# Where the query-side products of the second cross attention stand in a decoder's step loop

**Trace summary.** One profiled execution on the slowest core, in us unless ns is written; L12 is line 12 of the kernel. 1 busy time (PEld: TensorE's weight loads), 2 busy tenths in 40 slices (PEclk: granted clock), 3 DMA queues, 4 the chain that ended last, 5 costly groups with the idle time before them and its releaser, 6 DMA issues. The chain is left out here.

```text
span 902.7 us, 13680 instructions; the slowest of 8 cores (891.7 to 902.7 us)
## 1 busy us (share of the span) xinstructions
PE 761.1 (84%) x4862; PEld 688.4 (76%) x4862; DVE 534.7 (59%) x1316; ACT 443.5 (49%) x885; POOL 224.3 (25%) x153
## 2 busy tenths in 40 slices
PE   0699999835899999998446489999999999999967
PEld 0588888725798989896333278788999999999855
DVE  5647888746364655554356457566665666656544
ACT  1555777526465656443210355555655565454430
POOL 0567887316322314000030211100230131000000
PEclk9899999965799999999778599999999999999978
DMA  8005676243230301000222100001020011120030
GB/s 225 21 18 162 166 220 204 91 108 120 105 101 26 106 1 58 1 1 1 73 67 71 41 24 12 1 1 74 32 80 22 1 58 48 35 60 1 1 93 13
DMA packets 41067, 57.40 MB, mean 64 GB/s; under 512 B 3748, under 2 KB 33832, under 8 KB 41000
## 3 DMA queue, kind: packets, MB, share of 16 engines
q1 hardware_dynamic: 41000, 56.52, 21.5%
HBM read 52.06 MB, written 4.46 MB: 63 GB/s over the span
## 5 line engine op out<-in xcount | busy, mean ns | idle before, releaser
L1475 PE MATMUL banks<-NA,TH 128*128 128x384 f32 (+1 forms) x416 | 122.7, 363 | 0.0
L1561 ACT ACTIVATE TH<-banks 128x512 fp32r<-128x512 f32 (+1 forms) x128 | 66.4, 519 | 80.4 <-PE banks L1461 80.3
L1476 PE MATMUL banks<-NA,TL 128*128 128x192 f32 (+1 forms) x416 | 103.9, 250 | 0.0
L1667 DVE TENSOR_TENSOR TL<-banks,TH 128x512 fp32r<-128x512 f32 (+1 forms) x128 | 74.6, 585 | 23.2 <-ACT TH L1561 22.8
L1476 PEld LDWEIGHTS banks<-NA,TL 128*128 128x128 f32 (+1 forms) x416 | 79.5, 191 | 0.0
L1475 PEld LDWEIGHTS banks<-NA,TH 128*128 128x128 f32 (+1 forms) x416 | 78.1, 188 | 1.1
L1607 ACT ACTIVATE PR<-banks,mneg 128x804 f32<-128x804 f32 x64 | 59.2, 930 | 38.1 <-DVE mneg L1706 38.1
L1085 PE MATMUL banks<-NA,TH 128*128 128x384 f32 (+2 forms) x260 | 77.3, 365 | 0.0
L1461 PE MATMUL banks<-ident,PR 128*128 128x128 f32 (+1 forms) x416 | 66.9, 274 | 2.0 <-DVE TL L1667 1.3
L1086 PE MATMUL banks<-NA,TL 128*128 128x192 f32 (+2 forms) x260 | 65.9, 253 | 0.0
L1671 DVE TENSOR_REDUCE mx<-banks 128x2 f32<-128x804 f32 x64 | 63.0, 985 | 1.6 <-PE banks L1453 1.6
(11 more groups left out here) (340 smaller groups left out, 2008.8 us busy)
## 6 DMA issues: line engine op xcount, KB each, us to landing
first<-in_w_in SPq DMA_DIRECT2D x16, 512.0 KB, 5.1
second<-in_w_out1T SPq DMA_DIRECT2D x16, 512.0 KB, 6.9
raw_in<-in_ctxA SPq DMA_DIRECT2D x6, 804.0 KB, 5.6
raw_in<-in_ctxC SPq DMA_DIRECT2D x6, 804.0 KB, 5.7
we<-wep SPq DMA_DIRECT2D x16, 256.0 KB, 5.9
NA<-we SPq DMA_DIRECT2D x16, 256.0 KB, 6.0
raw_in<-in_ctxN SPq DMA_DIRECT2D x6, 672.0 KB, 4.1
raw_in<-in_ctxN SPq DMA_DIRECT2D x6, 576.0 KB, 3.8
```

The costliest lines, as they stand in the source:

```text
L1475: pe.matmul(J[:, 0:2 * CC], TH[0:k, t * P:(t + 1) * P], NA[0:k, v % 2, t, :], start=(t == 0), stop=False)
L1476: last = pe.matmul(J[:, 0:CC], TL[0:k, t * P:(t + 1) * P], NA[0:k, v % 2, t, 0:CC], start=False, stop=(t == KT - 1))
L1561: act.activation(TH[0:k, t0 * P:t1 * P], TB[i % 2][0:k, 0:(t1 - t0) * P], ACT.Copy).then_inc(high, 1)
L1667: dve.tensor_tensor(TL[0:k, t0 * P:t1 * P], TB[i % 2][0:k, 0:(t1 - t0) * P], raw(TH[0:k, t0 * P:t1 * P]), ALU.subtract).then_inc(low, 1)
```

**Timings so far.**

- median of 3 runs: 900.48 us (898.3 to 953.13)
- profiled execution: time, span of the slowest core: 904.43 us, 902.7 us
- spans of the 8 cores: 891.7 to 902.7 us
- TensorE matmul busy, of the span: 761.1 us (84%)
- VectorE, ScalarE, GpSimd busy: 534.7, 443.5, 224.3 us
- matmuls of `keyed` (L1435), 48: 15.6 us
- matmuls of `query` (L1426), 48: 8.6 us
- TensorE idle before L1426: 7.8 us, 5.1 of it for VectorE's QL
- TensorE idle before L1435: 4.7 us
- granted TensorE clock, 500 to 520 us: 0.50
- granted TensorE clock, 530 to 540 us: 0.83
- granted TensorE clock, 540 to 840 us: 1.00

**Computes.**

```python
q = hidden_states @ Wq
k = encoder_hidden_states @ Wk
v = encoder_hidden_states @ Wv
...
scores = jnp.einsum('bhsd,bhkd->bhsk', q, k) * scale
probs = jax.nn.softmax(scores, axis=-1)
out = jnp.einsum('bhsk,bhkd->bhsd', probs, v)
...
out = out @ Wo + bo
```

**Modification.** The two keyed products of a pair no longer stand at the end of a step but between the value products of that step (after value tile 4 and value tile 9), one pair further ahead: step n now makes those of pair n+2, where it was n+1. The query that closes a step is that of pair n+3, where it was n+2. Step 0 makes up the lead: the keyed products of pair 1 stand between its scores, and those of pair 2 and the queries of pairs 2 and 3 behind them. The splitting of the first half of the value weights (`values_high(0)`, `values_low(0)`) moves from ahead of the first query into step 0, ahead of the first exponential, and the additions of the output bias on GpSimd move back. The number of matmuls is the same.

```diff
--- before.py
+++ after.py
@@ -1281,18 +1281,19 @@
         STEPS = N + 3
         TJ = [(0, 4), (4, 8), (8, 12), (12, KT)]
 
-        ring = [("q", 0, 0), ("a", 0, 0), ("c", 0, 0), ("q", 1, 0), ("a", 1, 0), ("c", 1, 0), ("q", 2, 0)]
+        ring = [("q", 0, 0), ("a", 0, 0), ("c", 0, 0), ("q", 1, 0), ("a", 1, 0), ("c", 1, 0), ("q", 2, 0),
+                ("a", 2, 0), ("c", 2, 0), ("q", 3, 0)]
         for n in range(1, STEPS):
             if n <= N:
                 ring += [("t", n - 1, j) for j in range(4)]
+            if n + 2 < NJ:
+                ring += [("a", n + 2, 0), ("c", n + 2, 0)]
             if n >= 3:
                 ring.append(("v", n - 3, 0))
             if 2 <= n < N + 2:
                 ring.append(("u", n - 2, 0))
-            if n + 1 < NJ:
-                ring += [("a", n + 1, 0), ("c", n + 1, 0)]
-            if n + 2 < NJ:
-                ring.append(("q", n + 2, 0))
+            if n + 3 < NJ:
+                ring.append(("q", n + 3, 0))
         place = {x: i for i, x in enumerate(ring)}
 
         def block_of(n):
@@ -1390,13 +1391,14 @@
                 pair_low(1, 0)
                 pair_low(1, 1)
                 pair_low(2, 0)
-                pool.wait_ge(self.bo_in, 16)
-                for t in range(TT):
-                    pool.tensor_tensor(X[:, t, :], X[:, t, :], OT[:, NJ - 1, :], ALU.add).then_inc(based, 1)
                 for n in range(1, NJ - 1):
                     pair_low(n + 1, 1)
                     if n + 2 < NJ:
                         pair_low(n + 2, 0)
+                    if n == 2:
+                        pool.wait_ge(self.bo_in, 16)
+                        for t in range(TT):
+                            pool.tensor_tensor(X[:, t, :], X[:, t, :], OT[:, NJ - 1, :], ALU.add).then_inc(based, 1)
                 for v in range(2):
                     for i in range(4):
                         i0, s = 4 * v, v % 2
@@ -1461,7 +1463,7 @@
                         last = pe.transpose(J[0:k, o:o + P], PR[:, n % 2, t * P:t * P + k], ident[:, :])
                     last.then_inc(ring_ready, 1)
 
-                def values(n):
+                def values(n, p):
                     v, j = divmod(n, NJ)
                     J = UB[n % 2]
                     if v >= 2 and j == 0:
@@ -1474,6 +1476,10 @@
                             pe.wait_ge(low, 4 * n + t // 4 + 1)
                         pe.matmul(J[:, 0:2 * CC], TH[0:k, t * P:(t + 1) * P], NA[0:k, v % 2, t, :], start=(t == 0), stop=False)
                         last = pe.matmul(J[:, 0:CC], TL[0:k, t * P:(t + 1) * P], NA[0:k, v % 2, t, 0:CC], start=False, stop=(t == KT - 1))
+                        if t == 4 and p < NJ:
+                            keyed("a", p)
+                        if t == 9 and p < NJ:
+                            keyed("c", p)
                     last.then_inc(pv_ready, 1)
 
                 def back(n):
@@ -1508,17 +1514,20 @@
                             scores(n, c)
                         if 1 <= n <= N:
                             turn(n - 1, c)
+                        if n == 0 and c in (1, 2):
+                            keyed(("a", "c")[c - 1], 1)
+                    if n == 0:
+                        query(2)
+                        keyed("a", 2)
+                        keyed("c", 2)
                     if 1 <= n <= N:
-                        values(n - 1)
+                        values(n - 1, n + 2)
                     if n >= 3:
                         project(n - 3)
                     if 2 <= n < N + 2:
                         back(n - 2)
-                    if n + 1 < NJ:
-                        keyed("a", n + 1)
-                        keyed("c", n + 1)
-                    if n + 2 < NJ:
-                        query(n + 2)
+                    if n + 3 < NJ:
+                        query(n + 3)
 
             @block.scalar
             def _(act):
@@ -1580,7 +1589,6 @@
 
                 pair_high(0, 0)
                 pair_high(0, 1)
-                values_high(0)
                 take_query(0)
                 pair_high(1, 0)
                 take_keyed("a", 0)
@@ -1589,10 +1597,17 @@
                 take_query(1)
                 pair_high(2, 0)
                 for n in range(STEPS):
-                    if 1 <= n and n + 1 < NJ:
-                        pair_high(n + 1, 1)
+                    if n == 0:
+                        take_keyed("a", 1)
+                        take_keyed("c", 1)
+                        pair_high(2, 1)
+                        take_query(2)
+                        pair_high(3, 0)
+                        values_high(0)
                     if 1 <= n and n + 2 < NJ:
-                        pair_high(n + 2, 0)
+                        pair_high(n + 2, 1)
+                    if 1 <= n and n + 3 < NJ:
+                        pair_high(n + 3, 0)
                     if 1 <= n <= N:
                         for j in range(4):
                             lift(n - 1, j)
@@ -1607,6 +1622,9 @@
                             act.activation(PR[:, n % 2, 2 * hf * CH:2 * (hf + 1) * CH].rearrange("p (c k) -> p c k", c=2),
                                            SBK[:, 2 * hf:2 * hf + 2, 0:CH], ACT.Exp, bias=mneg[:, n % 2:n % 2 + 1], scale=-1.0,
                                            accum_out=sums[:, n % 2, hf:hf + 1]).then_inc(exped, 1)
+                    if n + 2 < NJ:
+                        take_keyed("a", n + 2)
+                        take_keyed("c", n + 2)
                     if 1 <= n <= N:
                         m = n - 1
                         act.wait_ge(pv_ready, m + 1)
@@ -1618,11 +1636,8 @@
                         i = place[("u", n - 2, 0)]
                         act.wait_ge(ring_ready, i + 1)
                         act.activation(UT[:, 0, :, :], turned_bank(i), ACT.Copy).then_inc(ut_high, 1)
-                    if n + 1 < NJ:
-                        take_keyed("a", n + 1)
-                        take_keyed("c", n + 1)
-                    if n + 2 < NJ:
-                        take_query(n + 2)
+                    if n + 3 < NJ:
+                        take_query(n + 3)
                     if n == NJ - 2:
                         values_high(1)
                     split_next(n)
@@ -1682,7 +1697,6 @@
 
                 dve.wait_ge(wq_high, 1)
                 dve.tensor_tensor(WQ[:, 1, :, :], self.pair_raw(0)[0], raw(WQ[:, 0, :, :]), ALU.subtract).then_inc(wq_low, 1)
-                values_low(0)
                 query_low(0)
                 keyed_low("a", 0)
                 keyed_low("c", 0)
@@ -1697,6 +1711,10 @@
                         lower(m, 0)
                     if n < N:
                         least(n, 0)
+                    if n == 0:
+                        keyed_low("a", 1)
+                        keyed_low("c", 1)
+                        values_low(0)
                     if 1 <= n <= N:
                         lower(m, 1)
                         lower(m, 2)
@@ -1706,6 +1724,11 @@
                         dve.tensor_reduce(mneg[:, n % 2:n % 2 + 1], mx[:, n % 2, :], AX.X, ALU.min).then_inc(m_ready, 1)
                     if 1 <= n <= N:
                         lower(m, 3)
+                    if n == 0:
+                        query_low(2)
+                    if n + 2 < NJ:
+                        keyed_low("a", n + 2)
+                        keyed_low("c", n + 2)
                     if n >= 3:
                         take_values(n - 3)
                     if 1 <= n <= N:
@@ -1719,11 +1742,8 @@
                         i = place[("u", n - 2, 0)]
                         dve.wait_ge(ut_high, n - 1)
                         dve.tensor_tensor(UT[:, 1, :, :], turned_bank(i), raw(UT[:, 0, :, :]), ALU.subtract).then_inc(ut_low, 1)
-                    if n + 1 < NJ:
-                        keyed_low("a", n + 1)
-                        keyed_low("c", n + 1)
-                    if n + 2 < NJ:
-                        query_low(n + 2)
+                    if n + 3 < NJ:
+                        query_low(n + 3)
                     if n == NJ - 2:
                         values_low(1)
```

**Forecast.** TensorE was taken to bound the stage. Steps 1 to 6 at -11 us and step 0 at +7 us summed to -4 us, with nothing changed behind step 7: 896.5 us, between 891 and 902.

**After the run.** New time over old: 0.9957, so close to no change.

| | before | after |
|---|---|---|
| median of 20 runs | 901.62 us | 897.6 us |
| ratio of after to before, 95% interval | | 0.9957 [0.9944, 0.9969] |
| spans of the 8 cores of the profiled execution | 891.7 to 902.7 us | 884.9 to 896.8 us |
| TensorE matmul busy on the slowest core | 761.1 us | 763.0 us |

The kernel is 0.43% faster, 3.9 us of 901.6 (5.0 to 2.8 by the interval).

The account below looks back on a forecast made before the run.

Parts of the forecast that it names:

- The forecast's reason: In steps 1 to 6, nothing waits any more on a keyed product in its own step.
- Steps 1 to 6 give 11 us: The six steps fall from 81.5 us to 70.5 us, which removes 11 us.
- A step with no query side: Base length of each of steps 1 to 6 without query work: 10.15 us, 60.9 us for six.
- the projections not yet due: In steps 1 to 6, projections not yet due take off about 1 us.
- Step 0 costs 7 us: Step 0 loses 7 us: first exponential near 532.5 us instead of 526.35, step 1 near 537.5 instead of 530.48.
- The 1 us on the credit side: In step 0, the first query starts 1 us earlier, already counted in the loss of 7 us.
- Behind step 7 nothing changes: The stage behind step 7 keeps its time, with no gain or loss.
- The clock in step 0: After TensorE's wait in step 0, keyed products 2 and query 3 run at half clock.
- The way to the other side: Half clock through step 1, over 1 us of wait every step: 6 us back against 9 lost, 903.5 us.

**Why the prediction was right, and which of its steps missed.**

The forecast was 896.5 us, 4 us less than before, made of -11 us in steps 1 to 6 and +7 us in step 0. Measured were 897.6 us and -3.9 us.

**Main cause.** The gain comes from putting the keyed products between the value products instead of behind them. With that alone, one pair of lead and step 0 untouched, the kernel took 895.55 us (ratio 0.9931). With the lead and the new step 0 but the keyed products behind the value products it took 905.16 us (1.0036). Between the value products, the high and low parts of a keyed product are taken and its PSUM bank comes free while TensorE has value products to do. Behind them TensorE has to wait until VectorE has made the low part: in steps 1 to 6 of that slower kernel it waited 3.9 us in all, 0.81 us of it ahead of one projection, though nobody needed the keyed product for another step. (In that kernel they stood ahead of the projection. The lead with the exact place of before, behind projection and turned sum, was not run.)

The forecast's reason was that nothing waits on a keyed product in its own step any more, and it put lead and place together. That reason holds for the changed kernel, but the lead is not what removed the waits. With the new place alone, one pair ahead as before, the waits for low parts of keyed products and for their banks fell from 5.9 us to 0.3 us in steps 1 to 6 (those for low parts of turned probabilities rose from 0.2 to 0.7 us).

**Steps 1 to 6 give 11 us: right in the total, by terms that cancel.** Forecast were 70.5 us for the six steps, measured 70.31 (81.52 before). A step with no query side was put at 10.15 us, as step 7 took before, but that step was 0.6 us longer than the later ones, as it met part of the value-weight split; step 6 after the change, the first without query side, took 9.57. So the base was 3.5 us too high. The keyed products cost 1.7 us a step (forecast at most 1.57 each, 7 us together; 8.7 measured), the queries 1.6 us (forecast 0.9 each, 3.6 together; 6.3 measured), and the projections not yet due took off 2.0 us, not 1. These are read from step lengths: 11.30 us with keyed products alone, 12.87 with both, 11.44 and 12.26 in steps 1 and 2. That the errors sum up to 0.2 us is luck.

Not all of the 11.2 us is won. With the new place alone the six steps took 74.60 us, so the place gives 6.9 us. Of the other 4.3, about 3.3 us are the two keyed products and the query of one pair, which moved into step 0 (the two steps that lose them are 1.5 and 1.7 us shorter), and 1.1 us is the slow clock that moved off step 1.

**Step 0 costs 7 us: right, in size and mostly in cause.** Step 1 begins 6.63 us later on core 5, and between 6.0 and 7.7 us later on each of the eight cores. TensorE rests 7.02 us instead of 3.08, as VectorE makes the low value weights ahead of the second half of the minimum. The first exponential came 20.1 us behind the first query, where the forecast has 20.2. The 1 us on the credit side stands elsewhere than forecast: the first query does not start earlier (it follows the start of TensorE's transposes ahead of it by 3.68 us in both kernels), but the first keyed products wait 1.85 us for its low part instead of 2.82. With the split back in the preamble step 1 began 3.3 us earlier, the stage ended 2.27 us earlier, and the kernel took 895.55 us. That is the time of the kernel without the extra pair of lead, too (the last step begins at 323.99 and 323.86 us): the second pair of lead gains nothing over one pair, and nearly all that the change gives away against these two is the move of the split.

**"Behind step 7 nothing changes": this is the step that failed, at its near end.** The forecast's sum has no term for step 7, so it took it to be as long as before, 10.15 us. It takes 11.68. In VectorE's list the split of the second value weights stands ahead of step 7's first low part, 2.0 us. Before, TensorE came to step 7 late, held 1.50 us by the low part of a keyed product, while ScalarE was already making the high parts of the split; it met the rest of it as 0.6 us over the 9.55 us of later steps. Without that hold it meets all of it, waits 1.75 us for a low part of the turned probabilities, and 1.5 us of the gain turns into a new wait. With the split given to GpSimd step 7 took 9.63 us. From step 8 on nothing changes, 9.54 us a step in both kernels, as forecast.

**The sum.** On core 5, the first scores, step 0, steps 1 to 6 and step 7 give -0.97 + 7.60 - 11.21 + 1.53 = -3.05 us; the eight cores give -3.0 to -4.4, 3.55 us on average, and the kernel -3.9. The missed 1.5 us (0.5 on the cores whose step 7 had begun at a low clock before) is no larger than the interval of the measured gain is wide (5.0 to 2.8 us), so the total alone would not have shown it.

**The clock in step 0: partly right.** The keyed products behind the long rest ran at 1.2 GHz as said (six of them 2.90 us), but the clock came back within query 3: granted 0.50 at its start, at 530.04 us, and 1.00 from 530.4 us on (1.06 us for its six products, against 1.65 for the first query at 1.2 GHz).

**The way to the other side did not come.** It had the clock at half through step 1 and over 1 us of wait in every step. The granted clock of step 1 was 1.00, and TensorE waited 0.3 us for a keyed low part in steps 1 to 6 together.

The Trainium skill ("PSUM — Partial Sum Buffer", Engine vs sequencer instructions) has the queues of ScalarE, VectorE and GpSimd as strict FIFO. The trace agrees: after the change, a reduction whose scores were ready at 519.3 us began at 524.91, behind the value weights ahead of it in VectorE's list.

**What to carry to other kernels.**

Where an operation's result has to be taken by other engines before its buffer can be used again, put it into the middle of a long run of independent work, not at the end of the step: the place removed the waits here with one pair of lead (895.55 us), and a second pair of lead without it did not (905.16 us). Lead helps the data but not the buffer ring, and each bit of lead has to be filled at the start, where little covers it. After a wait has been removed, look at what that wait had been hiding: work of another engine that used to fall into it, such as the weight split ahead of step 7, becomes the next wait.

**What the runs showed of the hardware.**

The slow clock came to different work for rests of different length. Windows of 2 us on core 5 (us, then each engine's busy time, then PEclk, DMA share, GB/s), first after the change, then for the changed kernel with the first value-weight split back in the preamble:

```profile
520.10:522.10 2.00, 0.00 (x0) 0.00 (x0) 0.00 (x0) 1.95 (x5) 0.76 (x2) 1.00 0.34 93
522.10:524.10 2.00, 0.00 (x0) 0.00 (x0) 1.25 (x2) 0.70 (x2) 0.00 (x0) 0.84 0.11 38
524.10:526.10 2.00, 0.00 (x0) 0.00 (x0) 1.77 (x5) 1.14 (x1) 0.00 (x0) 0.50 0.00 0
526.10:528.10 2.00, 1.09 (x3) 0.93 (x4) 0.75 (x2) 1.99 (x5) 0.00 (x0) 0.50 0.00 0
528.10:530.10 2.00, 1.87 (x6) 0.95 (x4) 0.69 (x1) 0.84 (x3) 0.00 (x0) 0.50 0.00 0
530.10:532.10 2.00, 2.00 (x14) 1.96 (x15) 0.83 (x2) 1.35 (x4) 0.00 (x0) 0.95 0.00 0
```

```profile
513.80:515.80 2.00, 0.44 (x2) 0.01 (x1) 0.01 (x1) 2.00 (x6) 0.00 (x0) 1.00 0.00 0
515.80:517.80 2.00, 1.26 (x9) 1.26 (x10) 1.27 (x2) 0.72 (x2) 0.00 (x0) 1.00 0.00 0
517.80:519.80 2.00, 2.00 (x10) 1.88 (x9) 1.38 (x4) 1.45 (x5) 0.97 (x2) 0.55 0.00 0
519.80:521.80 2.00, 2.00 (x10) 1.88 (x9) 1.88 (x4) 0.36 (x1) 1.83 (x3) 0.60 0.41 128
```

TensorE had rested 7.02 us in the first (to 527.01 us), 1.86 and 2.30 us in the second (to 512.62 and 516.54 us). With the 7.02 us rest the clock fell during it, and was back when step 1 began at 530.94 us: the slow stretch fell onto keyed products and a query. From the first of these to step 1 it took 3.93 us, and 4.71 us with the two short rests, at full clock but with the wait of 2.30 us among them. With the short rests the clock fell only after work had resumed, onto the scores of step 1 (from 517.33 us), as in the kernel before behind a rest of 3.08 us (0.50 from 530.3 to 532.3 us). The price can be read from two kernels whose step 1 has the same matmuls: 12.58 us with the new place and one pair of lead, with the clock at 0.62 and 0.52 for 4 us of it, against 11.44 us in the changed kernel, 1.1 us. So a shorter rest did not give back all that it was shorter by.

A wait at the end of step 6 was followed by a slow stretch, too, in the kernel before, but on four of the eight cores only. On core 0 its step 7 began behind 1.50 us of waiting for QD, the low part of a keyed product, and the granted clock was 0.77, 0.50 and 0.87 in the three windows from 600 to 606 us; the step took 11.11 us, where core 5, at full clock behind the same wait, took 10.15. The runs do not show what sets the cores apart. Core 0:

```profile
602.00:604.00 2.00, 2.00 (x9) 1.89 (x8) 1.75 (x5) 0.37 (x1) 0.00 (x0) 0.50 0.00 0
```

After the change step 7 took 11.7 us on all eight cores, so on those four the change added 0.5 us to it and not 1.5.

GpSimd took 1.29 us for the 128x512 subtraction that VectorE did in 0.69, 1.9 times as long. The Trainium skill ("GPSIMD Engine Reference", Engine selection) has it at about twice for operations with two inputs, and the trace agrees. In step 7 it was still the better place, as GpSimd had been idle for 20.89 us: the step took 9.63 us instead of 11.69. The time of the kernel did not show it (ratio 0.9956, against 0.9957 with the split on VectorE).
